# Column factor moved from the attention products into [Wh, 1], one VectorE product per 1,024 columns, and a Q/K chain placed two units later

**Trace summary.** One profiled execution on the slowest core, in us unless ns is written; L12 is line 12 of the kernel. 1 busy time (PEld: TensorE's weight loads), 2 busy tenths in 40 slices (PEclk: granted clock), 3 DMA queues, 4 the chain that ended last, 5 costly groups with the idle time before them and its releaser, 6 DMA issues. The chain is left out here.

```text
span 773.8 us, 14687 instructions
## 1 busy us (share of the span) xinstructions
PE 699.2 (90%) x4926; PEld 498.9 (64%) x4926; DVE 628.2 (81%) x1412; ACT 517.4 (67%) x604; POOL 138.2 (18%) x141
## 2 busy tenths in 40 slices
PE   6899999898989989898938999999999999999992
PEld 6598999797979979797913444444444444444441
DVE  4665788979798896979739788889797988788896
ACT  2684667485646748465427787878878787878870
POOL 0144343333334333333300000000000000000000
PEclk9999999999999989999969999999999999999997
DMA  8548777576685747759201011112111121112000
GB/s 230 197 162 289 250 272 273 186 247 247 213 285 179 271 161 251 266 193 314 89 4 55 28 54 51 47 54 69 55 36 61 54 68 54 43 53 68 0 14 14
DMA packets 39359, 105.62 MB, mean 137 GB/s; under 512 B 6160, under 2 KB 14736, under 8 KB 39312
## 3 DMA queue, kind: packets, MB, share of 16 engines
q1 hardware_dynamic: 39312, 105.08, 39.7%
HBM read 86.20 MB, written 18.87 MB: 136 GB/s over the span
## 5 line engine op out<-in xcount | busy, mean ns | idle before, releaser
L778 PE MATMUL x_banks<-wh,work 128*128 128x129 f32 x2048 | 263.0, 284 | 1.3 <-ACT r_rows L478 1.3
L778 PEld LDWEIGHTS x_banks<-wh,work 128*128 128x128 f32 x2048 | 246.7, 198 | 1.6 <-ACT r_rows L478 1.5
L1020 ACT ACTIVATE work<-t_banks,p_shift 128x1024 f32<-128x1024 f32 x128 | 142.6, 1114 | 66.2 <-PE t_banks L1166 49.7
L456 POOL TENSOR_SCALAR edges_out<-work 128x1024 uint8<-128x1024 int32 x128 | 136.5, 1067 | 243.2 <-DVE work L612 243.2
L1076 DVE TENSOR_TENSOR work<-work 128x1024 f16<-128x1024 f32 x128 | 156.5, 1222 | 3.6 <-DVE y L337 0.8
L1012 ACT ACTIVATE t_banks<-stage 128x1024 f32<-128x1024 uint8 x128 | 131.5, 1028 | 18.5 <-PE t_banks L1216 14.0
L1073 DVE CAST work<-work 128x1024 f16<-128x1024 f32 x128 | 88.5, 692 | 53.8 <-ACT work L1020 46.3
L612 DVE SCALAR_TENSOR_TENSOR work<-work,col_factors,t_banks 128x512 f32<-128x512 f32 x128 | 92.9, 741 | 34.5 <-ACT work L494 23.2
L612 DVE SCALAR_TENSOR_TENSOR work<-relu_more,col_factors,t_banks 128x512 f32<-128x512 f32 x128 | 92.3, 741 | 22.1 <-ACT relu_more L494 16.6
L1176 PE MATMUL x_banks<-work,v_parts 128*128 128x512 f16 x256 | 97.3, 380 | 12.6 <-DVE work L1076 12.3
L494 ACT ACTIVATE work<-r_rows,col_factors 128x512 f32 (+1 forms) x128 | 95.9, 806 | 10.3 <-DVE work L612 9.5
(11 more groups left out here) (132 smaller groups left out, 515.0 us busy)
## 6 DMA issues: line engine op xcount, KB each, us to landing
stage<-in_adj_dram SPq DMA_DIRECT2D x32, 2048.0 KB, 8.2
edges_t<-edges_out SPq DMA_DIRECT2D x32, 512.0 KB, 8.8
stage<-edges_t SPq DMA_DIRECT2D x32, 512.0 KB, 3.3
x_rows<-in_x_dram SPq DMA_DIRECT2D x4, 512.0 KB, 6.0
out_dram<-y SPq DMA_DIRECT2D x8, 256.0 KB, 4.0
w_ext<-in_L_gnn_W_dram SPq DMA_DIRECT2D x1, 64.0 KB, 1.8
w_raw<-in_L_gnn_Wq_dram SPq DMA_DIRECT2D x1, 64.0 KB, 2.1
w_raw<-in_L_gnn_Wk_dram SPq DMA_DIRECT2D x1, 64.0 KB, 1.9
```

The source lines that it names most:

```text
L456: pool.tensor_scalar(MK[:, q, i:i + 2 * ROWS], WM[:, u % 4, :].bitcast(i32), MASK_DOWN, 1.0, ALU.mult, ALU.mult).then_inc(mask_ready, 1)
L778: last = nc.tensor.matmul(ACC[:, c, 0:P + 1], WM[:, u % 4, i:i + P], V0[:, jt, :], start=(jt == 0 and c % 2 == 0), stop=(jt == NT - 1), sk ...
L1020: nc.scalar.activation(P32[:, u % 2, :], T[:, u % 2, :, :].rearrange("p h i -> p (h i)"), ACT.Exp, scale=1.0 / (QK_SCALE * QK_SCALE), bias ...
```

**Old kernel.**

- median of 3 runs: 774.81 us (774.4 to 775.42)
- the profiled execution's own time, its span: 775.43 us, 773.8 us
- PE busy: 699.2 us (90%)
- DVE busy: 628.2 us (81%)
- ACT busy: 517.4 us (67%)
- POOL busy: 138.2 us (18%)

**Task.**

```python
def _L0_gnn_ref(h, adj, cv_values, W, a):
    Wh = h @ W
    f1, f2 = Wh @ a[:128, 0], Wh @ a[128:, 0]
    e = leaky_relu(f1[:, None] + f2[None, :], negative_slope=0.2) + 0.5 * cv_values[:, None]
    att = softmax(where(adj > 0, e, -9e15), axis=1)
    return elu(att @ Wh)

def _L1_gnn_ref(features, adj, Wq, Wk):
    Qn, Kn = cos_normalize(features @ Wq.T), cos_normalize(features @ Wk.T)
    att = softmax(where(adj > 0, Kn @ Qn.T, -9e15), axis=1)
    prop = att @ features              # rows without an edge keep their features
    return 0.5 * prop + 0.5 * features

x = layernorm(x + _L0_gnn_ref(x, adj, cv, W, a))
x = layernorm(x + _L1_gnn_ref(x, adj, Wq, Wk))
```

**Patch.** The column factor d_j is taken out of the products and multiplied once into the rows of [Wh, 1] (`V0`) by VectorE, in four parts after its first four units (`scale_rows`); TensorE waits for each part before the sums that use it. ScalarE now writes the ratio (a copy scaled by a column factor, no bias), and VectorE takes the larger of it and 1 and multiplies by the edges. Since no factor per column is left in that instruction, one instruction does both tiles of a unit, 1,024 columns. The instruction that negated the factor, and its array, go. The parts that VectorE does between its products are given in steps per unit: 2 for the norms (as before), 3 for the rows. The Q/K chain of block b-2 is placed later: on TensorE x1's transposes, Q and K, and the transposes of the result in units 1, 2 and 13 (0, 1 and 11 before); on ScalarE in units 1, 3 and 14 (0, 2 and 12); on VectorE the norms from unit 4 (3) and the low halves from unit 14 (13).

```diff
@@ -469,22 +469,21 @@
                 act.wait_ge(shifts_ready, 1)
                 nc.scalar.activation(BD[:, 0, :], WH[:, :, 1], ACT.Exp, bias=SH[:, 0:1],
                                      scale=SC[:, 0:1]).then_inc(bd_ready, 1)
-                nc.scalar.activation(BD[:, 2, :], WH[:, :, 1], ACT.Exp, bias=SH[:, 1:2],
+                nc.scalar.activation(BD[:, 1, :], WH[:, :, 1], ACT.Exp, bias=SH[:, 1:2],
                                      scale=SC[:, 1:2]).then_inc(bd_ready, 1)
 
                 def rows_factor(k, bank):
 
                     act.wait_ge(f1_psum, k + 1)
                     nc.scalar.activation(RB[:, k * ROWS:(k + 1) * ROWS], bank, ACT.Exp,
-                                         bias=SH[:, 2:3], scale=SC[:, 2:3]).then_inc(r_ready, 1)
+                                         bias=SH[:, 2:3], scale=SC[:, 1:2]).then_inc(r_ready, 1)
 
                 for k in range(5):
                     rows_factor(k, F1[k])
-                act.wait_ge(nb_ready, 1)
                 act.wait_ge(bd_ready, 2)
                 act.wait_ge(r_ready, 1)
 
-                def relu(b, u, first):
+                def ratio(b, u, first):
 
                     if not (first and u < 4):
                         act.wait_ge(w_ready, b * UN + u - 3)
@@ -492,9 +491,9 @@
                     for h in range(2):
                         jt = 2 * u + h
                         last = nc.scalar.activation(R[u % 4][:, h * ROWS:(h + 1) * ROWS],
-                                                    RB[:, bass.ds(b * ROWS, ROWS)], ACT.Relu,
-                                                    bias=BD[:, 1, jt:jt + 1], scale=BD[:, 2, jt:jt + 1])
-                    last.then_inc(relu_ready, 1)
+                                                    RB[:, bass.ds(b * ROWS, ROWS)], ACT.Copy,
+                                                    scale=BD[:, 1, jt:jt + 1])
+                    last.then_inc(ratio_ready, 1)
 
                 def copy_out(e):
                     act.wait_ge(pv_done, (e + 1) * UN)
@@ -505,22 +504,22 @@
                 def run_block(b, behind):
 
                     for u in range(UN):
-                        relu(b, u, behind == 0)
+                        ratio(b, u, behind == 0)
                         if behind == 0 and 2 <= u < 5:
                             rows_factor(u + 3, F1[u + 3])
                         if behind == 0 and u == 5:
-                            nc.scalar.activation(G[:, 1, :], G[:, 0, :], ACT.Exp, scale=SC[:, 3:4]).then_inc(g_ready, 1)
+                            nc.scalar.activation(G[:, 1, :], G[:, 0, :], ACT.Exp, scale=SC[:, 2:3]).then_inc(g_ready, 1)
                         if behind == 0 and u == UN - 1:
                             act.wait_ge(r_ready, NB)
-                        if u == at(0) and behind > 1:
+                        if u == at(1) and behind > 1:
                             fin_act_x1t(act, fin, b - 2)
-                        if u == at(2) and behind > 1:
+                        if u == at(3) and behind > 1:
                             fin_act_squares(act, fin, b - 2)
                         if u == at(2) and behind > 0:
                             copy_out(b - 1)
                         if u == at(9) and behind > 0:
                             fin_act_exp(act, fin, b - 1)
-                        if u == at(12) and behind > 1:
+                        if u == at(14) and behind > 1:
                             fin_act_high(act, fin, b - 2)
 
                 run_block(0, 0)
@@ -577,13 +576,20 @@
                 link(nc.vector.reduce_max(FL[:, 0:1], FL[:, :], AX))
                 nc.vector.tensor_scalar(FLAG[:, :], FL[:, 0:1], spread, None, ALU.is_gt)
 
-                for k, factor in enumerate((1.0, ALPHA, ALPHA - 1.0, THETA)):
+                for k, factor in enumerate((1.0, ALPHA - 1.0, THETA)):
                     last = nc.vector.tensor_scalar(SC[:, k:k + 1], FL[:, 0:1], spread, factor, ALU.is_le, ALU.mult)
                 link(last)
                 nc.vector.tensor_scalar(SH[:, 0:2], SC[:, 0:2], SG[:, 1:2], -1.0, ALU.mult, ALU.mult)
-                nc.vector.tensor_tensor(SH[:, 2:3], SC[:, 2:3], SG[:, 1:2], ALU.mult).then_inc(shifts_ready, 1)
+                nc.vector.tensor_tensor(SH[:, 2:3], SC[:, 1:2], SG[:, 1:2], ALU.mult).then_inc(shifts_ready, 1)
                 dve.wait_ge(bd_ready, 1)
-                nc.vector.tensor_scalar(BD[:, 1, :], BD[:, 0, :], -1.0, None, ALU.mult).then_inc(nb_ready, 1)
+                dve.wait_ge(consts, 7)
+
+                def scale_rows(k):
+
+                    t = slice(k * NT // 4, (k + 1) * NT // 4)
+                    d = BD[:, 0, t].rearrange("p (t o) -> p t o", o=1).broadcast_to([P, NT // 4, P + 1])
+                    nc.vector.tensor_tensor(V0[:, t, :], V0[:, t, :], d, ALU.mult).then_inc(v_scaled, 1)
+
 
                 def mean():
 
@@ -602,20 +608,19 @@
                 def unit(b, u, first, parts):
 
                     g = b * UN + u
-                    dve.wait_ge(relu_ready, g + 1)
+                    dve.wait_ge(ratio_ready, g + 1)
                     dve.wait_ge(t_ready, g + 1)
                     if not (first and u < 4):
                         dve.wait_ge(pv_done, g - 3)
                         dve.wait_ge(mask_ready, g - 3)
-                    for h in range(2):
-                        jt = 2 * u + h
-                        last = nc.vector.scalar_tensor_tensor(
-                            out=WM[:, u % 4, h * ROWS:(h + 1) * ROWS], in0=R[u % 4][:, h * ROWS:(h + 1) * ROWS],
-                            scalar=BD[:, 0, jt:jt + 1], in1=AT[:, u % 4, h, :].bitcast(i16), op0=ALU.add, op1=ALU.mult)
-                        if h == 1:
-                            last.then_inc(w_ready, 1)
-                        for part, start, n in parts:
-                            steps(part, n[h] if u >= start else 0)
+                    nc.vector.scalar_tensor_tensor(
+                        out=WM[:, u % 4, :], in0=R[u % 4], scalar=1.0,
+                        in1=AT[:, u % 4, :, :].bitcast(i16).rearrange("p h i -> p (h i)"),
+                        op0=ALU.max, op1=ALU.mult).then_inc(w_ready, 1)
+                    for part, start, n in parts:
+                        steps(part, n if u >= start else 0)
+                    if first and u < 4:
+                        scale_rows(u)
 
                 dve.sem_inc(fin.qk_done, 1)
                 hc = Chain(dve, h_chain, 7)
@@ -669,14 +674,13 @@
 
                     parts = []
                     if behind == 0:
-                        parts += [(mean(), at(3), (2, 2))]
+                        parts += [(mean(), at(3), 4)]
                     if behind > 1:
-                        parts += [(fin_dve_normed(dve, fin, b - 2, qc), at(3), (1, 1))]
+                        parts += [(fin_dve_normed(dve, fin, b - 2, qc), at(4), 2)]
                     if behind > 0:
-                        part = rows(b - 1)
-                        parts += [(part, at(5), (1, 1)), (part, at(5), (1, 0))]
+                        parts += [(rows(b - 1), at(5), 3)]
                     if behind > 1:
-                        parts += [(fin_dve_low(dve, fin, b - 2), at(13), (1, 1))]
+                        parts += [(fin_dve_low(dve, fin, b - 2), at(14), 2)]
                     for u in range(UN):
                         unit(b, u, behind == 0, parts)
                     for part, _, _ in parts:
@@ -770,6 +774,8 @@
                         pe.wait_ge(consts, 7)
                     elif u == 0:
                         pe.wait_ge(fin.os_ready, b)
+                    if first and u % UC == 0:
+                        pe.wait_ge(v_scaled, u // UC + 1)
                     pe.wait_ge(w_ready, b * UN + u + 1)
                     for h in range(2):
                         jt = 2 * u + h
@@ -796,12 +802,12 @@
                             pe.wait_ge(sx_ready, 1)
                             nc.tensor.matmul(X[:, 3, 0:P], SXW[:, :], WX[:, 2:P + 2], start=True, stop=True)\
                                 .then_inc(mean_psum, 1)
-                        if u == at(0) and behind > 1:
+                        if u == at(1) and behind > 1:
                             pe.wait_ge(fin.qk_done, b - 1)
                             fin_pe_x1t(pe, fin, b - 2)
-                        if u == at(1) and behind > 1:
+                        if u == at(2) and behind > 1:
                             fin_pe_qk(pe, fin, b - 2)
-                        if u == at(11) and behind > 1:
+                        if u == at(13) and behind > 1:
                             fin_pe_qkt(pe, fin, b - 2)
 
                 run_block(0, 0)
```

More of the change, by code:

```diff
@@ L112, in build @@
         WORK = sb("work", [P, 6, 2 * ROWS], fp32)
-        RN = sb("relu_more", [P, 2, 2 * ROWS], fp32)
+        RN = sb("ratio_more", [P, 2, 2 * ROWS], fp32)
         MK = sb("edges_out", [P, QC, UC * 2 * ROWS], u8)
@@ L136, in build @@
         MWH = sb("mean_wh", [P, P], fp32)
```

(8 more changed lines are left out.)

**After the run.** Change in run time: -0.64%.

The kernel after takes 769.79 us (median of 4 runs, 769.15 to 771.92) against 775.12 us before (median of 4 runs; the page before has three of them), a ratio of 0.9936 with a 95% interval of 0.9915 to 0.9958. It is faster, by 5.3 us, where 749 us, 26 us less, had been forecast. The profiled execution took 771.92 us (span 770.3 us), against 775.43 us before.

The account below looks back on a forecast made before the run. TensorE was taken to set layer 0's pace at 2.29 us a unit; 4 to 4.7 us saved in each of six blocks (24 to 28 us), against 1 to 2 us for block 0's scalings, gave 749 us, between 739 and 761.

Parts of the forecast that it names:

- The wait that was to go: In six layer 0 blocks, TensorE's transposes of Q and K wait 3.68 us for VectorE's scalings; nearly all goes.
- 2.3 us from the later places: Q/K chain: TensorE reaches the transposes two units later (4.6 us), VectorE begins norms one unit later, net 2.3 us.
- 1.5 us from the cheaper products: VectorE's product as one instruction (1226 ns) instead of two of 740 ns: 1.5 us by the tenth unit.
- a merged product saves VectorE about 0.2 us a unit, 3 us a block: VectorE's product in layer 0: one instruction a unit instead of two, about 0.2 us a unit, 3 us a block.
- the 24 to 28 forecast for both parts: Layer 0: later places and cheaper products together save 24 to 28 us over six blocks.
- 4 to 4.7: Us saved in each of the six layer 0 blocks that carry the Q/K chain.
- The 1 to 1.5 us a block that the forecast left for a shorter stop behind the transposes: TensorE may stop once more for VectorE's scalings and row steps, too shortly for the clock to fall: 1 to 1.5 us.
- its rival for every block: Later chain pushes VectorE steps into the next block, TensorE stops as long, clock falls, scalings added: 778 us; slower 3%.
- The scalings of [Wh, 1] in block 0: Four VectorE scalings, about 1.2 us each, partly exposed because TensorE waits for the first: cost 1 to 2 us.

**Why the forecast of 749 us missed: VectorE saved nothing, and GpSimd's packing held its steps.**

In short: the forecast took 3 us a block off VectorE for products of 1,024 columns. VectorE's busy time rose by 0.6 us a block instead, from 39.6 to 40.2, because GpSimd's packing held its steps for longer (7.5 us a block, before 5.3) and because its instructions overlapped less (4.2 us, before 7.0). A block runs from x1's transposes to the next; "held" is the time that steps beside a packing take beyond their shortest.

- The wait that was to go: it went, by another way than forecast. Before, TensorE waited 3.7 us in each of six blocks for the scaled Q and K, and before the wait was over its clock fell from the upper level, 2.4 GHz, to the lower, 1.2; afterwards the wait is 0.5 us and the granted clock is 1.00 through the five blocks compared (0.93 to 0.96 before). The forecast added 2.3 us from the later places and 1.5 us from the cheaper products. With the later places alone and half products kept, the wait was already down to 0.2 us, so the places are worth 3.5 us of it. That the sum came to the right wait, although the products gave nothing, is luck. (The 1.5 us also do not follow from 0.2 us a unit and ten units, which give 2.0.)
- The step that failed: that a merged product saves VectorE about 0.2 us a unit, 3 us a block, with TensorE at 2.29 us a unit as the pace wherever nothing holds it. For the instruction it is right: 1217 ns where two halves took 1.41 us from start to end. For the engine it is wrong: over five blocks of each trace the products save 4.5 us a block, and longer holds (2.2) and lost overlap (2.8) take 5.0 back. So once the one wait was gone, VectorE held TensorE up elsewhere: 3.2 us a block, of which 1.5 before x1's transposes, 1.1 for products and 0.5 for the scaled Q and K. Even the kernel with half products and the later places, 764.7 us against 774.5, has TensorE waiting 2.2 us a block for products, so a gain of 10 us, not of the 24 to 28 forecast for both parts. In the kernel after, a block became shorter by 1.05 us (45.37 to 44.32), not by 4 to 4.7.
- The cause of the hold. GpSimd starts packing a unit as soon as its product is ready, and needs 1.05 us. Before, the next half product (0.74 us, not slowed by it) covered part of that, and the step behind was held about 0.45 us. After the change all the steps of a unit stand directly behind the product, in the packing's way: a 4-column step of 0.16 us took 0.94 us and ended with the packing. The Trainium skill, "SBUF — State Buffer", section "Who interferes with whom", says that VectorE and GpSimd share a port pair as an exclusive lock and that a VectorE instruction with two SBUF inputs contends with a GpSimd instruction that reads SBUF, while one with at most one SBUF input outside the two-port modes does not; `tensor_scalar` it counts among the instructions that can enter these modes. By that rule the trace agrees for most: the steps held have two SBUF inputs or are a `tensor_scalar` with one, and the product, which reads one of its inputs from PSUM, is not held. The trace has one kind of `tensor_scalar` that was not held, a comparison on 4 columns (L636): 0.16 us each of the six times that it began with 1.07 us of packing left.
- The main cause of the missing gain, shown. With the packing begun only behind the steps, so that it lies under the next product, and nothing else changed, the kernel took 746.7 us instead of 769.8, a block 40.06 us instead of 44.32, and the held time 1.6 us instead of 7.5. With the packing left in its place but cut to 64 of 1,024 columns it took 746.9 us. With the Q/K chain at its old places, moving the packing brought 783.7 us down to 750.0. ScalarE as the cause is shut out by the same traces: in the kernel after, VectorE waits 2.5 us a block for ScalarE's ratios, and in the kernel with the packing moved 3.4 us, while a block is 4.3 us shorter.
- That 746.7 us lies near the forecast of 749 us does not bear the forecast out. 5.3 of the 7.5 us held were there before the change too, and the forecast took nothing off for them; moving the packing removes these as well. How much of the 20.8 us between forecast and result comes from the added 2.2 us of hold alone, and how much from the 2.8 us of overlap lost, no run separates. With the packing moved the overlap is as small (3.9 us), but VectorE is then busy for only 34.6 of 40.06 us, so its loss no longer shows.
- The 1 to 1.5 us a block that the forecast left for a shorter stop behind the transposes: mis-sized. In the kernel after, a block takes 44.3 us, 4.3 us more than the 40.1 it takes once the packing is out of the way. Of that, about 3 us are the waits for VectorE named above; the rest is busy time of TensorE itself (41.1 against 39.8 us).
- The chain's later end does cost something after the last block: TensorE has little else to do there, waits 6.3 us for the low halves, and the next 16 sums take 3.31 us at the lower clock. The profiled kernel was 6.9 us ahead before that block (329.48 against 336.36 at x1's transposes) and 3.7 us after it (390.86 against 394.58 at the end of VectorE's last instruction of the layer). The forecast named this shape as its rival for every block: a stop as long as before, the clock falling with it. In the other blocks it came at 1.5 us and with the clock at full speed.
- The scalings of [Wh, 1] in block 0, put at 1 to 2 us: nothing of them shows. They took 1.23 us three times and 2.07 us once (held by a packing), but TensorE's first sums started no later (36.07 us against 36.45).
- The merged product is a loss in this kernel as changed, taken with the factor's move that it needs: 764.7 us without it and 769.8 with it at the new places, 774.5 and 783.7 at the old ones. It becomes a gain only together with the moved packing: at the old places 750.0 us with merged products against 775.7 with halves. Half products with moved packing at the new places were not run, so how much of 746.7 us needs the merged product there is open. Nor was a kernel with half products and a short packing, which would price the 5.3 us of hold that were there before.

**What to carry to other kernels.**

Before pricing a shorter VectorE instruction, look at what GpSimd runs beside it and at what will stand there afterwards: an instruction that GpSimd does not disturb (here one with a PSUM operand) can be the cover for those that it does. If short steps on an engine have means of several times their shortest (here 0.94 against 0.16 us), look in the timeline for the instruction on the other engine with which they end. Place the work of the two engines against each other on purpose, with one semaphore, and keep the covered instruction shorter than its cover (here 1.05 us under 1.22; under a half product of 0.74 us the same move brought nothing, 775.7 against 774.2 us). And when one wait of an engine is taken away, add up the busy time of the next engine per block: here VectorE was busy for 39.6 of 45.4 us, so little room was left behind the wait.

**What the runs showed of the hardware that had not been expected.**

- The hold is as long as what remains of the packing. In the kernel before, 32 steps of one kind (L305) that began beside a packing took a median of 0.60 us, with 0.59 us of packing left, and 0.16 us elsewhere; in the kernel after, 21 steps (L302) took 0.94 us with 0.93 us left, and 0.17 us elsewhere.
- Not every VectorE instruction is held: in the kernel after, statistics over 128 columns (L315) took 0.28 us beside a packing and 0.27 us elsewhere, and products 1.22 and 1.21 us.
- It goes both ways. In block 0 a scaling of [Wh, 1] that had started first stretched the packing from 1.05 to 1.86 us, and one that had started second took 2.07 us itself instead of 1.23:

```profile
38.62 1.23 DVE L591 TENSOR_TENSOR wh<-wh,col_factors 128x1032 f32<-128x1032 f32 x1
38.90 1.86 POOL L456 TENSOR_SCALAR edges_out<-work 128x1024 uint8<-128x1024 int32 x1 [0.42 <-DVE work L616]
...
41.17 1.11 POOL L456 TENSOR_SCALAR edges_out<-work 128x1024 uint8<-128x1024 int32 x1 [0.42 <-DVE work L616]
...
41.29 2.07 DVE L591 TENSOR_TENSOR wh<-wh,col_factors 128x1032 f32<-128x1032 f32 x1
```

- ScalarE's pass became shorter too, 1.33 us for two tiles instead of 1.51, when it no longer took a bias per partition and was a scaled copy; ScalarE was not the limit, and VectorE waited for it less than before (2.5 us a block, before 5.3), so no loss comes from it.
